# A routed feed-forward layer: tokens scattered once by expert pair, with running sums kept in SBUF

## The diff under test

The tokens are grouped by their pair of chosen experts: 28 pairs, put in 16 segments, each with one higher expert (`HI`) and up to two lower ones, where neighbouring segments share a region of `rows_d` that fills from both ends. A token is scattered once, and its row also carries `x1` (copied in by a DMA in SBUF), its 8 expert weights and its number: 265 words for 132. Chunks of 128 rows, at most 143, are visited twice, by the lower and by the higher expert, some once more; a tile is four visits, and there are 80 tiles for 71. The `x1` part, the weights and the number of a chunk stay in SBUF (`acc`, loaded by ScalarE's queue during the first 36 tiles) and VectorE adds each visit's result there, times the token's weight. GpSimd scatters a chunk to the output when the table says that its last visit is done. The layer norm's scale and shift and `b1` are folded into `w1` as it is prepared. The tables are longer, and the padding writes are 16 of 128 rows for 9 of 512. Half of the cast in the tile stage moves from VectorE to ScalarE, and TensorE waits for halves. The diff, cut to its core:

```diff
-PAIRS = 2 * B * N
-TP = 512
-TC = TP // 128
-NT = (PAIRS + E * (TP - 1)) // TP
-RB, YB = 4, 4
+TP = 128
+HI = [1, 2, 3, 3, 4, 4, 5, 5, 5, 6, 6, 6, 7, 7, 7, 7]
+LO_DOWN = [None, 0, 0, None, 0, 2, 0, 2, None, 0, 2, 4, 0, 2, 4, 6]
+LO_UP = [0, 1, 1, 2, 1, 3, 1, 3, 4, 1, 3, 5, 1, 3, 5, None]
+NS = len(HI)
+NR = NS - 1
+NC = 2 * NR
+NI = 3 * NS
+NJ = (B * N + NS * (TP - 1)) // TP
+VT = 4
+N_PAIRED = sum(a is not None and b is not None for a, b in zip(LO_DOWN, LO_UP))
+NT = (2 * NJ + N_PAIRED + E * (VT - 1)) // VT
+NV = NT * VT
+RB = 4
 CAP = B * N + TP
-META = 4
-
-ROW = D + META
+END = NR * CAP
+META = E + 1
+XW = D
+AW = XW + META
+ROW = D + AW
+IDLE, SPARE = NJ, NJ + VT
+SLOTS = SPARE + RB * VT
+NQ = -(-NJ // VT) * VT
+LOADS, DONE = NV, NV + NQ
+TAB = DONE + NJ
+EARLY = NQ // VT
...
+        acc = sb("acc", [128, SLOTS * AW])
+        x1 = acc[:, 0:B * D].rearrange("p (b d) -> p b d", b=B)
+        row_out = acc[:, B * D:B * D + 4 * GB * ROW].bitcast(I32).rearrange("p (a b r) -> p a b r", a=4, b=GB)
...
+            def copy_x1(g, kg):
+                sp.wait_ge(s_x1, g + 1)
+                if since(g, 4):
+                    sp.wait_ge(s_scat[kg], (g - kg) * 16)
+                sp.dma_start(row_out[:, kg, :, D:D + XW].bitcast(F32), x1[:, of(g), :]).then_inc(s_x1_row[kg], 16)
...
+            write_pads(sp, range(0, NR // 2))
...
             def load_rows(t, k):
-                r = sp.value_load(tabs[0:1, bass.ds(t, 1)], min_val=0, max_val=E * CAP)
-                sp.dma_start(meta_in[:, k, :, :], rows_d[bass.ds(r, TP), D:ROW].rearrange("(c p) r -> p c r", p=128))\
-                    .then_inc(s_meta_in[k], 16)
-                sp.dma_start_transpose(rT[:, k, :, :], rows_h[bass.ds(r, TP), 0:2 * D]).then_inc(s_rT[k], 16)
+                if since(t, RB):
+                    sp.wait_ge(s_up_ps, 2 * t - (2 * RB - 2))
+                for n in range(VT):
+                    r = sp.value_load(tabs[32:33, bass.ds(t * VT + n, 1)], min_val=0, max_val=END)
+                    sp.dma_start_transpose(rT[:, k, :, n * TP:(n + 1) * TP], rows_h[bass.ds(r, TP), 0:2 * D])\
+                        .then_inc(s_rT[k], 16)
...
-            def load_y(c, q):
-                sp.dma_start(y_in(q), yv[:, bass.ds(c * CB, CB), :]).then_inc(s_y_in[q], 16)
-
-            def store(c):
-                sp.wait_ge(s_c_sum, c + 1)
-                v = bass.ds(c * CB, CB)
-                sp.dma_start(ov[:, v, :], x1[:, v, :]).then_inc(s_stored, 16)
...
-                    for n in range(2 * GB):
+                    for n in range(GB):
                         pool.indirect_dma_start(
                             rows_d[:, :], bass.IndirectOffsetOnAxis(ap=idx[:, kg, n:n + 1], axis=0),
-                            row_out[:, kg, n % GB, :], None).then_inc(s_scat[kg], 16)
+                            row_out[:, kg, n, :], None).then_inc(s_scat[kg], 16)
...
-            def slot_b(s, k):
-                if tile(s) and not (isinstance(s, int) and s < 0):
-                    pool.wait_ge(s_yw, s + 1)
-                    pool.nop(nofuse=True)
-                    for c in range(TC):
-                        pool.indirect_dma_start(
-                            y_d[:, :],
-                            bass.IndirectOffsetOnAxis(ap=y_idx[:, k, c:c + 1], axis=0),
-                            yw[:, k % YB, c, :], None, bounds_check=PAIRS - 1,
-                            oob_is_err=False).then_inc(s_y_out[k % YB], 16)
-            phase_b(pool, slot_b)
...
+            for j in range(NJ):
+                done = pool.value_load(tabs[96:97, DONE + j:DONE + j + 1], min_val=1, max_val=NT)
+                pool.wait_ge(s_acc, done)
+                pool.nop(nofuse=True)
+                pool.indirect_dma_start(
+                    out_rows, bass.IndirectOffsetOnAxis(ap=acc[:, (j + 1) * AW - 1:(j + 1) * AW].bitcast(I32), axis=0),
+                    acc[:, j * AW:j * AW + D], None, bounds_check=B * N - 1, oob_is_err=False).then_inc(s_out, 16)
...
+            write_pads(act, range(NR // 2, NR))
...
+            def load_acc(t, k):
+                if since(t, RB):
+                    act.wait_ge(s_acc, t - (RB - 1))
+                for n in range(VT):
+                    at = t * VT + (LOADS + n)
+                    r = act.value_load(tabs[32:33, bass.ds(at, 1)], min_val=0, max_val=END)
+                    a = act.value_load(tabs[0:1, bass.ds(at, 1)], min_val=0, max_val=(SLOTS - 1) * AW)
+                    act.dma_start(acc[:, bass.ds(a, AW)].bitcast(I32), rows_d[bass.ds(r, TP), D:ROW]).then_inc(s_acc_in[k], 16)
+
+            for t in range(2):
+                load_acc(t, t)
+
+            def slot_b(s, k, early):
                 t, q = s + 1, (k + 1) % 2
                 if tile(t):
-                    e = act.value_load(tabs[0:1, bass.ds(t + NT, 1)], min_val=0, max_val=E - 1)
-                    if since(t, 2):
-                        act.wait_ge(s_hid_lo, 2 * t - 2)
                     for half in range(2):
+                        v = slice(half * HC // 2, (half + 1) * HC // 2)
                         act.wait_ge(s_up_ps, 2 * t + (half + 1))
-                        act.nop(nofuse=True)
-                        for c in range(half * HC // 2, (half + 1) * HC // 2):
-                            last = act.activation(hid(q)[:, c, :], ps_up[:, c, :], ACT.Gelu,
-                                                  bias=b1c[:, bass.ds(e * HC + c, 1)], scale=1.0 / WS)
-                        last.then_inc(s_gelu, 1)
-                t, q = s, k % 2
-                if tile(t):
-                    act.wait_ge(s_down_ps, t + 1)
-                    act.wait_ge(s_sel, 3 * t + 3)
-                    r = k % YB
-                    if since(t, YB):
-                        act.wait_ge(s_y_out[r], (t - r) * (16 * TC // YB))
-                    for c in range(TC):
-                        last = act.activation(yw[:, r, c, :], ps_y(q)[:, c, :], ACT.Copy,
-                                              scale=w_sel[:, k, c:c + 1])
-                    last.then_inc(s_yw, 1)
+                        if since(t, 2):
+                            act.wait_ge(s_hid_lo, 2 * t + (half - 3))
+                        act.activation(hid(q)[:, v, :], ps_up[:, v, :], ACT.Gelu, scale=1.0 / WS).then_inc(s_gelu, 1)
+                        if half == 0:
+                            if since(t, 2):
+                                act.wait_ge(s_down_ps, t - 1)
+                            act.wait_ge(s_gelu, 2 * t + 1)
+                            act.copy(hid_h(q)[:, v, :], hid(q)[:, v, :]).then_inc(s_hid_hi, 1)
+                    if early and (not isinstance(t, int) or t + 2 < EARLY):
+                        load_acc(t + 2, (k + 3) % RB)
...
+                dve.tensor_tensor(both[:, :, :], spread(code[:, :], ALLC, 2), spread(codes[:, :], ALLC, 1),
+                                  ALU.is_equal).then_inc(s_both, 1)
...
+            def slot_b(s, k, early):
+                t, q = s + 1, (k + 1) % 2
                 if tile(t):
                     if since(t, 2):
                         dve.wait_ge(s_down_ps, t - 1)
                     for half in range(2):
                         v = slice(half * HC // 2, (half + 1) * HC // 2)
-                        dve.wait_ge(s_gelu, 2 * t + (half + 1))
-                        dve.tensor_copy(hid_h(q)[:, v, :], hid(q)[:, v, :]).then_inc(s_hid_hi, 1)
-                        dve.wait_ge(s_hid_hi, 2 * t + (half + 1))
+                        if half == 0:
+                            dve.wait_ge(s_hid_hi, t + 1)
+                        else:
+                            dve.wait_ge(s_gelu, 2 * t + 2)
+                            dve.tensor_copy(hid_h(q)[:, v, :], hid(q)[:, v, :]).then_inc(s_hid_hi1, 1)
+                            dve.wait_ge(s_hid_hi1, t + 1)
                         dve.tensor_tensor(hid_l(q)[:, v, :], hid(q)[:, v, :], hid_h(q)[:, v, :],
                                           ALU.subtract).then_inc(s_hid_lo, 1)
+                t, q = s, k % 2
+                if tile(t):
+                    e = dve.value_load(tabs[0:1, bass.ds(t + TAB, 1)], min_val=0, max_val=E - 1)
+                    offs = [dve.value_load(tabs[0:1, bass.ds(t * VT + n, 1)], min_val=0, max_val=(SPARE - 1) * AW)
+                            for n in range(VT)]
+                    if since(t, 1):
+                        dve.wait_ge(s_acc, t)
+                    if not since(t, 1):
+                        dve.wait_ge(s_no_id, 2)
+                    if early:
+                        dve.wait_ge(s_acc_in[k], t * 16 + (64 - 16 * k))
+                    dve.wait_ge(s_down_ps, t + 1)
+                    dve.nop(nofuse=True)
+                    for n in range(VT):
+                        a = acc[:, bass.ds(offs[n], D)]
+                        last = dve.scalar_tensor_tensor(a, ps_y(q)[:, n, :], acc[:, bass.ds(offs[n] + e + XW, 1)], a,
+                                                        ALU.mult, ALU.add)
```

(130 more changed lines are left out.)

533 lines of the change are left out of this document (336 added, 197 removed).

## The program it belongs to

```python
def reference(x, adj, W, a, Wr, br, ln_g, ln_b, W1, b1, W2, b2):      # x: 128 x 128 x 128, f32
    x = x + gnn(layernorm(x), adj, W, a)          # graph attention in each of the 128 batches
    xt = layernorm(x).reshape(16384, 128)         # then 8 experts, hidden size 512, two for each token
    top_p, top_idx = jax.lax.top_k(softmax(xt @ Wr + br), 2)
    weights = top_p / top_p.sum(-1, keepdims=True)
    xe = normalise(xt)[None] * ln_g[:, None] + ln_b[:, None]
    h = gelu(einsum('end,edh->enh', xe, W1) + b1[:, None], approximate=False)
    y = einsum('enh,ehd->end', h, W2) + b2[:, None]
    return x + (weights[..., None] * y_of_the_two_chosen_experts).sum(1)
```

## Baseline

| what | value |
|---|---|
| median of 3 runs | 979.17 us (978.35 to 981.54) |
| the profiled execution's own time | 981.2 us |
| its span | 979.3 us, 23157 instructions |
| busy share of the span | TensorE 72%, VectorE 72%, ScalarE 54%, GpSimd 60% |
| DMA traffic | 94.26 MB, 190431 packets |

### Its profile

One profiled execution on the slowest core, in us unless ns is written; L12 is line 12 of the kernel. 1 busy time (PEld: TensorE's weight loads), 2 busy tenths in 40 slices (PEclk: granted clock), 3 DMA queues, 4 the chain that ended last, 5 costly groups with the idle time before them and its releaser, 6 DMA issues.

```text
span 979.3 us, 23157 instructions
## 1 busy us (share of the span) xinstructions
PE 700.8 (72%) x6066; PEld 512.2 (52%) x6067; DVE 703.1 (72%) x2408; ACT 524.1 (54%) x1308; POOL 588.2 (60%) x560
## 2 busy tenths in 40 slices
PE   2888777676866675502999999999999999980000
PEld 2666666565755554400666666666666666660000
DVE  4489888887888889751777777777777777762554
ACT  1587676675767666301666666666666666650000
POOL 0003677666576667773577777877777777772000
PEclk9698788787789788555999999999999999995555
DMA  3315521111111111136343434343444343425998
GB/s 106 94 44 146 178 71 49 51 44 47 39 52 46 48 45 51 53 97 127 66 89 81 95 85 90 78 90 82 92 89 90 82 90 82 95 58 161 306 306 256
DMA packets 190431, 94.26 MB, mean 96 GB/s; under 512 B 122981, under 2 KB 181148, under 8 KB 190376
## 3 DMA queue, kind: packets, MB, share of 16 engines
q1 hardware_dynamic: 173096, 59.56, 25.6%
q0 software_dynamic: 17280, 34.13, 10.8%
HBM read 30.11 MB, written 46.74 MB: 78 GB/s over the span
## 4 chain that ended last, share of the span: by engine, by line
issue 30%; POOL 22%; PE 13%; DVE 13%; ACT 10%; DMA 9%; SPq 1%; ACTq 1%; POOLq 1%; DVEq 0%
POOL y_d L482 19%; DMA w1l<-y_d 6%; ACT arena L554 4%; PE ps L1009 4%; PE ps L943 3%; ACT arena L543 3%; POOL rows_d L472 3%; ACT arena L497 2%; PE ps L964 2%; PE ps L966 2%; DMA x<-in_x_dram 1%; DVE x L808 1%; DVE arena L745 1%; DVE x L923 1%; DVE x L925 1%
## 5 line engine op out<-in xcount | busy, mean ns | idle before, releaser
L482 POOL DMA_INDIRECT y_d<-yw,y_idx x284 | 328.7, 1157 | 107.8 <-issue 87.2
L472 POOL DMA_INDIRECT rows_d<-row_out,idx x256 | 257.2, 1005 | 191.7 <-issue 106.6
L580 ACT ACTIVATE arena<-ps,b1c 128x512 f32<-128x512 f32 x284 | 179.9, 684 | 54.4 <-PE ps L1055 48.4
L915 DVE TENSOR_TENSOR arena<-arena 128x1024 f16<-128x1024 f32 x142 | 174.0, 1225 | 4.9
L913 DVE CAST arena<-arena 128x1024 f16<-128x1024 f32 x142 | 106.2, 748 | 97.3 <-ACT arena L580 97.3
L1070 PE MATMUL ps<-w2h,arena 128*128 x2272 | 173.9, 219 | 0.0
L591 ACT ACTIVATE yw<-ps,w_sel 128x128 f32<-128x128 f32 x284 | 81.3, 368 | 131.7 <-PE ps L1070 131.7
L1070 PEld LDWEIGHTS ps<-w2h,arena 128*128 128x128 f16 x2272 | 136.0, 98 | 16.1 <-issue 16.1
L1053 PE MATMUL ps<-rT,w1h 128*128 128x512 f16 x284 | 109.0, 384 | 42.5 <-DMA rT<-rows_d 34.8
L943 PE MATMUL ps<-ident,arena 128*128 128x128 f32 x384 | 75.4, 329 | 62.0 <-ACT arena L554 28.7
L1070 PE MATMUL ps<-w2l,arena 128*128 x1136 | 109.8, 219 | 0.0
(11 more groups left out here) (167 smaller groups left out, 1111.3 us busy)
## 6 DMA issues: line engine op xcount, KB each, us to landing
x<-in_x_dram SPq DMA_DIRECT2D x16, 512.0 KB
w1h<-y_d SPq DMA_DIRECT2D x8, 1024.0 KB, 6.5
w1l<-y_d SPq DMA_DIRECT2D x8, 1024.0 KB, 7.1
out_dram<-x SPq DMA_DIRECT2D x16, 512.0 KB, 4.1
y_d<-yw,y_idx POOLq DMA_INDIRECT x284
w_stage<-in_L_ffn_W_dram SPq DMA_DIRECT2D x16, 256.0 KB, 2.6
rows_d<-row_out,idx POOLq DMA_INDIRECT x256, 2.3
rows_d<-pad SPq DMA_DIRECT2D x9, 264.0 KB, 4.4
```

The costliest lines, as they stand in the source:

```text
L472: pool.indirect_dma_start(rows_d[:, :], bass.IndirectOffsetOnAxis(ap=idx[:, kg, n:n + 1], axis=0), row_out[:, kg, n % GB, :], None).then_i ...
L482: pool.indirect_dma_start(y_d[:, :], bass.IndirectOffsetOnAxis(ap=y_idx[:, k, c:c + 1], axis=0), yw[:, k % YB, c, :], None, bounds_check=P ...
L580: last = act.activation(hid(q)[:, c, :], ps_up[:, c, :], ACT.Gelu, bias=b1c[:, bass.ds(e * HC + c, 1)], scale=1.0 / WS)
L915: dve.tensor_tensor(hid_l(q)[:, v, :], hid(q)[:, v, :], hid_h(q)[:, v, :], ALU.subtract).then_inc(s_hid_lo, 1)
```

## Forecast, written ahead of the run

Tiles were taken at TensorE's 5.70 us, with ScalarE's issuing slowing the first 36. The sum was 979 - 90 + 5 - 8 + 6 + 29 + 35 = 956, less some 15: 941 us, range 900 to 982.

## On the chip

Run time went up by 15.9%.

The changed kernel takes 1134.94 us (median of 4 runs, 1130.51 to 1141.73), the kernel before 980.36 us (4 runs, same chip). The ratio is 1.159, with a 95% interval of 1.155 to 1.163: slower by 155 us, where 941 us was forecast. The profile is of the slowest of the four runs (1141.73 us, span 1139.9).

What follows compares the result with a forecast made beforehand.

Steps and rivals of the forecast that it cites:

- The last stage goes: -90 us, 5 left: Last 94 us, TensorE idle: removing this stage saves about 90 us, some 5 us left for the last chunks' scatters.
- The first tile comes 8 us sooner: Behind stage A: fewer scatters end GpSimd's backlog, despite a longer table chain and 16 padding writes; some 8 us saved.
- 80 tiles for 71, at TensorE's 5.7 us: +29 us: Tile stage: 80 tiles at TensorE's own 5.70 us need 456 us against 427 for 71 tiles, +29 us.
- ScalarE's loads cost 1 us more per early tile: +35 us: First 36 tiles: ScalarE's four loads with eight register loads, hidden in part behind activations, add 1 us per tile, +35 us.
- five register loads per tile should mostly fit: Tile stage, VectorE: its five register loads per tile should mostly fit; no time was added for them.
- Less 15 us, because VectorE and ScalarE work in halves and GpSimd no longer paces tiles: Tile stage: TensorE waits piece by piece for VectorE's and ScalarE's halves, GpSimd no longer paces tiles; some 15 us less.
- Stage A: +6 us: Stage A: wider routing operations on VectorE, 30 columns for 8, add 6 us.

## Review

### Why the prediction was wrong

The main cause of the outcome: the change cuts the tile stage's transfers and sums from one unit of 512 rows into four chunks of 128 whose places come from a table, and each chunk costs register loads and issues on three engines' sequencers. SyncE's are the ones that bind: 1.17 us to issue each transposing load and 0.78 us of register work for it, four times a tile, 8.0 us where TensorE needs 5.8. The same cut made in the kernel before, and nothing else, took it from 978.1 to 1196.1 us. In the changed kernel, one transposing load per tile gave 1101.8 us for 1134.9; with ScalarE also issuing a single accumulator load, 1041.2; with VectorE also reading one place per tile, 950.7. These 184 us are the price of the small pieces. The last of these kernels has all the arithmetic but not the right places, and its output scatters write no rows; it is 3% faster than the kernel before. That the 8.3 MB of output writes would be free in it is likely but not shown: at 6.96 us per tile they were (6.96 with them, 6.97 without), and at 5.83 no run had them.

The prediction's steps, each in short, by the spans of the two profiled runs:

- "The last stage goes: -90 us, 5 left." Right, a little low: from the last tile's first matmul to the end it was 110.1 us and is 15.0, so -95.1 for -85. Chunks do finish along the way; GpSimd keeps pace.
- "The first tile comes 8 us sooner" after the routing. Right: 36.4 us became 28.1.
- "80 tiles for 71, at TensorE's 5.7 us: +29 us." TensorE's pace was nearly right: with all three sequencers relieved, the tiles came every 5.83 us. It just wasn't what set the pace. The difference to the kernel before was too small: between the first matmuls of the first and the last tile 458.8 us passed there and 411.1 before, +48 us. The 71 tiles had been priced at 6.0 us, up to 885 us, but came every 5.87; the rest, some 10 us, lay behind the last tile, and is what the end gave back beyond its forecast.
- "ScalarE's loads cost 1 us more per early tile: +35 us." The mechanism exists, the size was low: with one transposing load per tile, the early tiles take 8.6 us, 2.8 more than TensorE needs. The guess that this work hides behind the activations was too generous: ScalarE's sequencer spent 7.1 us of such a tile's 8.6 on the four loads and their registers, and of the 3.1 us of Gelus and cast about half ran behind it. But this did not set the total, as the single accumulator load showed (1135.5 us).
- The step that failed is what the prediction said of the other two engines: of SyncE's issuing in the tile stage it said nothing, so that its cost stood in the sum as 0, and of VectorE that "five register loads per tile should mostly fit". SyncE's cost was 8.0 us per tile, and the tile stage took 224.5 us more where 49 were forecast. The rows for it were there: eight padding writes with a register load each took 9.81 us, 1.23 each (the prediction says 1.3), and one without took 0.56, which leaves 0.67 for a register load; a transposing load took 1.24 us in the same trace. Four of each give 7.6 us per tile, above the 5.7 of TensorE. As for VectorE, its busy time of 4.3 us per tile (from the three groups of its lines) leaves 1.5 us under 5.8; its register loads need 3.6 and hide only 1.1 of it, which with 0.2 to 0.3 us of gaps between the accumulations makes the 6.96 us measured.
- "Less 15 us, because VectorE and ScalarE work in halves and GpSimd no longer paces tiles." Wrong, and counted twice: the +29 us already took the tiles from 6.0 us down to TensorE's own 5.7. With GpSimd busy 25 of 100 us in the tile stage and TensorE the limit, tiles took 5.83 us, against 5.87 in the kernel before. In both, three tiles in four take 5.7 to 5.8 us and one 6.2. The page of the kernel before has 19% of its chain of waits on GpSimd's result scatters, but with their gaps four of them filled 5.8 us per tile (4 x (1.16 + 0.30)), which is near the limit and not beyond it.
- "Stage A: +6 us." Too low: +39.6 us in the profiled run, +30 to +34 in the profiles of the variants of it, whose stage A is the same. 6.4 us of it lie ahead of the first group's maximum, in the start, where the folding of the weights is new (that it is the cause was not tested). The rest comes in the routing steps, every second group: the distances between the groups' maxima were 8.2 to 8.3 us in both kernels without a routing step, and with one about 2 us longer than before. Two timelines of VectorE, the kernel after and the kernel before, in the middle of the stage:

```profile
296.65 0.40 DVE L822 TENSOR_TENSOR both<-code,codes 128x240 bf16<-128x240 f32 x1
...
297.08 0.56 DVE L829 TENSOR_REDUCE blk_sum<-both 128x30 f32<-128x240 bf16 x1
...
298.94 0.41 DVE L837 TENSOR_TENSOR rank<-ps,both 128x240 f32<-128x240 f32 x1 [0.91 <-PE ps L1237]
...
299.50 0.40 DVE L844 TENSOR_REDUCE idx<-rank 128x8 int32<-128x240 f32 x1
```

```profile
271.87 0.22 DVE L683 TENSOR_TENSOR both<-oh 128x64 bf16<-128x64 f32 x1
...
272.12 0.28 DVE L696 TENSOR_REDUCE blk_sum<-both 128x8 f32<-128x64 bf16 x1
...
273.21 0.22 DVE L703 TENSOR_TENSOR eq<-ps,oh 128x64 f32<-128x64 f32 x1 [0.31 <-PE ps L1024]
...
273.97 0.21 DVE L714 TENSOR_REDUCE idx<-lg 128x8 int32<-128x64 f32 x1
```

From the mask of chosen columns to the last index it is 3.25 us after and 2.31 before: the operations on 240 columns take 0.4 us for 0.2, and VectorE waits 0.91 us for TensorE's two rank sums, where it waited 0.31 for one. That is half of the 2 us; where the other half of a routing step goes was not isolated.

In sum, of the 199 us between the forecast 941 and the span of 1139.9, 175 are the tile stage (+29 +35 -15 = +49 forecast, +224.5 measured), 34 stage A, and -10 the end.

The Trainium skill, "DMA: Bandwidth & Descriptors", section "Anatomy of one DMA — SWDGE (gpsimd) path", says of DMAs issued from GpSimd that the fixed cost of some 2 us is mostly completion, with about 50 ns of sequencer dispatch. The accumulator loads here, which ScalarE issues, took 2.0 us at the median from issue to landing; how much of that is completion no run here shows. On SyncE the small share of dispatch can't be assumed: a transposing load held its sequencer for 1.17 us, and here that time and not the completion was what counted.

### What to carry to other kernels

For every engine that issues DMAs or reads registers in a loop, sum its sequencer's time per turn (issues, register loads, address steps), and set that beside the busiest engine's turn; the busy rows of a page don't show it, the chain of waits does (SPq, ACTq, DVEq). Cutting a transfer into four that need their own table entries multiplies a cost that hardly depends on size, so a finer layout needs contiguous chunks, one register load for several of them, or fewer and larger units. And when one such limit is lifted, look for the next before you count the gain: here each of three gave back only what lay above the next one. The Trainium skill, "DMA: Bandwidth & Descriptors", section "Silent corruption: two transposing streams in flight at once", warns that transposing DMAs of two issuing engines in flight together can silently corrupt each other, so sharing the transposing loads with ScalarE's queue would need waits; no run here shows it.

### What the runs showed of the hardware

- A transposing DMA took SyncE 1.17 us to issue for 128 rows of 512 bytes and 1.23 to 1.25 us for 512 rows (medians; 1.25 for 128 rows, too, where the four of a tile share one register load); ScalarE's plain load of 128 rows of 548 bytes took 0.35 us.
- A register load from a table in SBUF with the steps around it cost about 0.7 to 0.8 us on SyncE and 0.71 us on VectorE, of which 0.4 to 0.5 us lie in two longer pieces; it is not counted as busy on any engine. Three fewer per tile on VectorE were worth 90 us over 80 tiles, 1.1 us each tile, after which TensorE was the limit.
- TensorE's granted clock in the tile stage followed its waits: 0.90 and 0.93 in the two windows of the changed kernel, where it was busy 78 and 81%, and 1.00 with the sequencers relieved, where it was busy 99%. A matmul of 512 columns took 0.38 us in most places and 0.63 in stretches of 3 to 4 us at the lower level. In the changed kernel one began 0.7 us after TensorE had come back from a wait of 2.2 us, and after a wait of 2.0 us (at 594.6 us) none did.
